# Attention sums in a graph network kernel: TensorE waits for a tabled count of weighted groups, and one-hots run four iterations ahead

**Trace summary.** The page is one execution under the profiler, slowest core; times in us unless marked ns, Lnnn a source line. Parts: engine busy times, 40 slices in busy tenths (PEclk is TensorE's granted clock), DMA queues, the critical chain, the costliest instruction groups (busy, mean ns, idle before and its releaser), DMA issues. The chain is left out here.

```text
span 6016.5 us, 106908 instructions
## 1 busy us (share of the span) xinstructions
PE 3699.8 (61%) x29332; PEld 3070.5 (51%) x29332; DVE 3610.2 (60%) x10962; ACT 1531.2 (25%) x3918; POOL 4144.0 (69%) x4416
## 2 busy tenths in 40 slices
PE   4765355566364344445555799999975864444556
PEld 2555355455353333445554577777754753344444
DVE  4699475699573235444554788888869952223235
ACT  0476000377100011000000455555540140000004
POOL 6677777377777746777776577777773447777772
PEclk8655698655596555555555899999987985555557
DMA  5687576488585544566772466666663732221221
GB/s 164 179 242 229 159 247 214 132 242 241 160 247 173 151 122 139 165 175 183 189 197 55 142 207 206 206 207 207 207 148 113 205 85 53 53 53 51 53 53 37
DMA packets 564739, 946.34 MB, mean 157 GB/s; under 512 B 122022, under 2 KB 225983, under 8 KB 563599
## 3 DMA queue, kind: packets, MB, share of 16 engines
q0 software_dynamic: 140576, 316.92, 21.1%
q1 hardware_dynamic: 263907, 405.95, 21.0%
q10 hardware_dynamic: 159712, 216.63, 11.7%
HBM read 705.34 MB, written 235.74 MB: 156 GB/s over the span
## 5 line engine op out<-in xcount | busy, mean ns | idle before, releaser
L256 POOL DMA_INDIRECT s_rows<-rel_tab,src_v x832 | 809.6, 973 | 272.5 <-issue 246.7
L256 POOL DMA_INDIRECT stash<-gat_tab,src_g x784 | 780.6, 996 | 251.8 <-issue 238.0
L256 POOL DMA_INDIRECT gcn_rows<-gcn_tab,src_g x784 | 751.9, 959 | 247.9 <-issue 236.2
L256 POOL DMA_INDIRECT ggn_rows<-ggn_tab,src_g x784 | 747.7, 954 | 248.3 <-issue 248.0
L256 POOL DMA_INDIRECT stash<-in_x,src_g x736 | 738.9, 1004 | 236.9 <-issue 223.1
L1595 PE MATMUL e_psb<-tmp,e_oh 128*128 x3328 | 553.4, 328 | 554.9 <-DVE e_oh L1566 459.3
L1595 PEld LDWEIGHTS e_psb<-tmp,e_oh 128*128 128x128 f32 x3328 | 495.7, 231 | 612.9 <-issue 612.8
L2108 PE MATMUL gcn_pso<-gcn_rows,gcn_oh 128*128 x1952 | 500.9, 438 | 484.1 <-SPq L965 396.4
L1940 PE MATMUL ggn_pso<-ggn_rows,ggn_oh 128*128 x1952 | 470.0, 417 | 492.2 <-SPq L965 486.1
L2108 PEld LDWEIGHTS gcn_pso<-gcn_rows,gcn_oh 128*128 128x128 f32 x1952 | 431.2, 325 | 510.2 <-issue 510.2
L1940 PEld LDWEIGHTS ggn_pso<-ggn_rows,ggn_oh 128*128 128x128 f32 x1952 | 405.8, 308 | 557.0 <-issue 557.0
(11 more groups left out here) (502 smaller groups left out, 8071.9 us busy)
## 6 DMA issues: line engine op xcount, KB each, us to landing
edge_v<-stash SPq DMA_DIRECT2D x392, 256.0 KB, 2.2
g_lo_rows<-lo_rows ACTq DMA_DIRECT2D x392, 256.0 KB
e_values<-edge_v SPq DMA_DIRECT2D x392, 256.0 KB, 4.2
oh_dram<-tmp ACTq DMA_DIRECT2D x208, 256.0 KB
s_oh<-oh_dram SPq DMA_DIRECT2D x208, 256.0 KB
edge_v<-acc SPq DMA_DIRECT2D x208, 256.0 KB
r_values<-edge_v SPq DMA_DIRECT2D x208, 256.0 KB, 3.0
tmp<-drel_rows ACTq DMA_DIRECT2D x208, 128.0 KB
```

The lines of the kernel that those rows point to most:

```text
L256: pool.indirect_dma_start(rows[:, t, :], None, tab[:, :], bass.IndirectOffsetOnAxis(ap=edges[:, t:t + 1], axis=0)).then_inc(s_land, 16)
```

**Starting point.**

| what | value |
|---|---|
| median of 3 executions | 6013.23 us (6009.44 to 6026.37) |
| profiled execution, its own time | 6018.44 us |
| span of its profile | 6016.5 us |
| busy: TensorE matmul / weight load | 3699.8 us (61%) / 3070.5 us (51%) |
| busy: VectorE, ScalarE, GpSimd | 3610.2 us (60%), 1531.2 us (25%), 4144.0 us (69%) |
| matmuls of the stage (both layers, L1595) | 553.4 us busy |
| VectorE's one-hots / weighting (L1566 / L1565) | 283.7 us / 268.5 us |

**Task.**

```python
def _gat_conv(h, src, dst, W, a_src, a_dst, bias):
    g = h @ W
    s = (g * a_src).sum(-1)
    d = (g * a_dst).sum(-1)
    e = jax.nn.leaky_relu(s[src] + d[dst], NEG_SLOPE)
    m = jax.ops.segment_max(e, dst, num_segments=N)
    ...
    ex = jnp.exp(e - m[dst])
    z = jax.ops.segment_sum(ex, dst, num_segments=N)
    alpha = ex / z[dst]
    out = jax.ops.segment_sum(g[src] * alpha[:, None], dst, num_segments=N)
    return out + bias
```

**Patch.** A table `need_row` is made once, in the stage that makes the other tables: for each iteration the number of groups that must be weighted, from the tile of its last visit. TensorE loads that number in each iteration and waits for it (`s_wv`), and waits for the one-hots of the iteration with a semaphore of their own (`s_oh`). VectorE makes the one-hots of four iterations first and then, after each group it weights, those of the iteration four further on, in a ring of 8 instead of 4. The weighted rows keep their 16 slots; their reuse waits for the same iteration of TensorE as before.

```diff
--- before.py
+++ after.py
@@ -53,6 +53,8 @@
 KEEP = 7
 WSLOTS = 16
 WCOLS = D + 3
+LEAD = 4
+AHEAD = LEAD + 4
 EARLY = 5
 KEPT_FIRST = 12
 KEPT_PREP = 32
@@ -134,6 +136,7 @@
         tm_v = sb(top, "tm_v", [P, VT])
         blkv_row = sb(top, "blkv_row", [1, VT], I32)
         bank_row = sb(top, "bank_row", [1, VT], I32)
+        need_row = sb(top, "need_row", [1, VT // GT], I32)
         ends_row = sb(top, "ends_row", [1, P], I32)
         pid = sb(top, "vt_pid", [P, 3])
         deg = sb(top, "deg", [P, NBP])
@@ -815,6 +818,8 @@
                     v.tensor_scalar(wslot_row[:, :], tile_i[:, :], WSLOTS * GT - 1, None, ALU.bitwise_and)
                     link(v.tensor_copy(blkv_row[:, :], blkb[0:1, :]))
                     v.tensor_scalar(bank_row[:, :], blkv_row[:, :], BANKS - 1, None, ALU.bitwise_and)
+                    link(v.tensor_scalar(need_row[:, :].unsqueeze(2), tile_i[:, :].rearrange("o (n t) -> o n t", t=GT)[:, :, GT - 1:GT], 2, None, ALU.arith_shift_right))
+                    link(v.tensor_scalar(need_row[:, :], need_row[:, :], 1, None, ALU.add))
                     link(v.tensor_scalar(viota[:, :], blkb[:, :], pid[:, 0:1], None, ALU.is_le))
                     v.tensor_reduce(ends_c[:, :], viota[:, :], AX, ALU.add).then_inc(s_ec, 1)
                     dve.wait_ge(s_tab, 2)
@@ -1513,7 +1518,7 @@
             live = GROUPS - first
             with phase() as st:
                 vr = sb(st, f"e{l}_values", [P, LOADED, GT, D])
-                oh = sb(st, f"e{l}_oh", [P, RING, GT, P])
+                oh = sb(st, f"e{l}_oh", [P, AHEAD, GT, P])
                 zero = sb(st, f"e{l}_zero", [P, WCOLS])
                 wv = tmp[:, :].rearrange("p (s w) -> p s w", w=WCOLS)
                 wv4 = wv.rearrange("p (g t) w -> p g t w", t=GT)
@@ -1522,6 +1527,7 @@
                 s_val = [sem(st, f"e{l}_val{k}") for k in range(LOADED)]
                 s_zero = sem(st, f"e{l}_zero_ready")
                 s_wv = sem(st, f"e{l}_weighted_ready")
+                s_oh = sem(st, f"e{l}_onehot_ready")
                 s_o = sem(st, f"e{l}_visits_added")
                 s_ev = sem(st, f"e{l}_banks_free")
                 s_tk = sem(st, f"e{l}_blocks_taken")
@@ -1554,47 +1560,53 @@
                     def _(dve):
                         v = nc.vector
 
-                        def step(i, k):
-                            n = i * WSLOTS + k
-                            if n >= RING:
-                                dve.wait_ge(s_o, i * (WSLOTS * GT) + (k + 1 - RING) * GT)
-                            if n < GROUPS:
-                                dve.wait_ge(s_val[k % LOADED], i * (WSLOTS // LOADED * 16) + (k // LOADED + 1) * 16)
-                                w = gx[:, :, bass.ds(n * GT, GT)]
-                                v.tensor_copy(wv4[:, k, :, D:WCOLS], w.rearrange("p h t -> p t h"))
-                                v.tensor_tensor(wv4[:, k, :, 0:D], vr[:, k % LOADED, :, :], w[:, 0, :].unsqueeze(2).to_broadcast([P, GT, D]), ALU.mult)
-                            v.tensor_tensor(oh[:, k % RING, :, :], iota[:, :].unsqueeze(1).to_broadcast([P, GT, P]),
-                                            drel_v[:, bass.ds(n * GT, GT)].unsqueeze(2).to_broadcast([P, GT, P]), ALU.is_equal).then_inc(s_wv, 1)
+                        def weighted(g):
+                            if g >= WSLOTS:
+                                dve.wait_ge(s_o, GT * (g - 3))
+                            k = g % WSLOTS
+                            dve.wait_ge(s_val[g % LOADED], g // LOADED * 16 + 16)
+                            w = gx[:, :, g * GT:(g + 1) * GT]
+                            v.tensor_copy(wv4[:, k, :, D:WCOLS], w.rearrange("p h t -> p t h"))
+                            v.tensor_tensor(wv4[:, k, :, 0:D], vr[:, g % LOADED, :, :], w[:, 0, :].unsqueeze(2).to_broadcast([P, GT, D]), ALU.mult).then_inc(s_wv, 1)
+
+                        def onehots(n):
+                            if n >= AHEAD:
+                                dve.wait_ge(s_o, GT * (n + 1 - AHEAD))
+                            v.tensor_tensor(oh[:, n % AHEAD, :, :], iota[:, :].unsqueeze(1).to_broadcast([P, GT, P]),
+                                            drel_v[:, n * GT:(n + 1) * GT].unsqueeze(2).to_broadcast([P, GT, P]), ALU.is_equal).then_inc(s_oh, 1)
 
                         v.memset(zero[:, :], 0.0).then_inc(s_zero, 1)
                         v.memset(acc[:, BLOCKS * D:NBP * D], 0.0)
                         v.memset(zx[:, BLOCKS * COLS:NBP * COLS], 0.0)
-                        for k in range(WSLOTS):
-                            step(0, k)
-                        for i in range(1, GROUPS // WSLOTS):
-                            for k in range(WSLOTS):
-                                step(i, k)
-                        for k in range(WSLOTS):
-                            step(GROUPS // WSLOTS, k)
+                        for n in range(LEAD):
+                            onehots(n)
+                        for g in range(GROUPS):
+                            weighted(g)
+                            if g + LEAD < ITERS:
+                                onehots(g + LEAD)
+                        for n in range(GROUPS + LEAD, ITERS):
+                            onehots(n)
                         dve.wait_ge(s_tk, BLOCKS)
                         finish(dve, None, s_fin, s_e)
 
                     @block.tensor
                     def _(pe):
-                        for i in range(0, ITERS // RING):
-                            for k in range(RING):
-                                n = i * RING + k
-                                if k % 2 == 0:
-                                    newest = pe.value_load(blkv_row[0:1, bass.ds(n * GT + (2 * GT - 1), 1)], min_val=0, max_val=BLOCKS - 1)
-                                    banks = several(mybir.EngineType.PE, bank_row[0:1, bass.ds(n * GT, 2 * GT)], BANKS - 1)
-                                    slots = several(mybir.EngineType.PE, wslot_row[0:1, bass.ds(n * GT, 2 * GT)], WSLOTS * GT - 1)
-                                    pe.wait_ge(s_ev, newest + 1)
-                                pe.wait_ge(s_wv, n + 1)
-                                for t in range(GT):
-                                    bank, slot = banks[k % 2 * GT + t], slots[k % 2 * GT + t]
-                                    nc.tensor.matmul(ps_b[:, bass.ds(bank, 1), 0:WCOLS].rearrange("p o d -> p (o d)"), oh[:, k, t, :],
-                                                     wv[:, bass.ds(slot, 1), :].rearrange("p o d -> p (o d)"),
-                                                     start=False, stop=True, skip_group_check=True).then_inc(s_o, 1)
+                        for n in range(ITERS):
+                            here = slice(n * GT, (n + 2) * GT)
+                            if n % 2 == 0:
+                                newest = pe.value_load(blkv_row[0:1, here.stop - 1:here.stop], min_val=0, max_val=BLOCKS - 1)
+                                banks = several(mybir.EngineType.PE, bank_row[0:1, here], BANKS - 1)
+                                slots = several(mybir.EngineType.PE, wslot_row[0:1, here], WSLOTS * GT - 1)
+                            need = pe.value_load(need_row[0:1, n:n + 1], min_val=1, max_val=GROUPS)
+                            pe.wait_ge(s_oh, n + 1)
+                            if n % 2 == 0:
+                                pe.wait_ge(s_ev, newest + 1)
+                            pe.wait_ge(s_wv, need)
+                            for t in range(GT):
+                                bank, slot = banks[n % 2 * GT + t], slots[n % 2 * GT + t]
+                                nc.tensor.matmul(ps_b[:, bass.ds(bank, 1), 0:WCOLS].rearrange("p o d -> p (o d)"), oh[:, n % AHEAD, t, :],
+                                                 wv[:, bass.ds(slot, 1), :].rearrange("p o d -> p (o d)"),
+                                                 start=False, stop=True, skip_group_check=True).then_inc(s_o, 1)
 
                     @block.scalar
                     def _(act):
```

**Outcome.** The kernel now needs 2.6% more time.

The changed kernel takes 6168.98 us (median of 4, 6163.39 to 6177.26) against 6014.90 us before (median of 4, taken beside it): a ratio of 1.0255, 95% interval 1.0235 to 1.0274. It is slower by 154 us where 10 us less was forecast.

A forecast was written before the change was run, and what follows sets the result against it. The prediction took GpSimd's gathers to bound both attention-sum stages, leaving only the tails to shrink. Its terms, -13.6 + 3.3 + 0.5 = -10 us, gave 6003 us, range 5990 to 6022.

The forecast's parts named there:

- Step 1: In both attention-sum stages GpSimd's gathers set the pace, 46.29 us busy of 60; only the tail behind the last gather can shrink.
- the forecast's own bound: In the dense stretch a TensorE pair of iterations must keep to 3.5 us: three groups in four gathers' 5.2 us.
- Step 2: One more TensorE register load per iteration in the tails: 0.15 us each, 11 iterations x 2 stages, 3.3 us added.
- way to slower: In the dense stretch, loads stalling TensorE's sequencer 0.5 us each make pairs 4.4 us, holding back gathers: near 6090 us; slower 0.13.
- The term for making the table: Making the table costs VectorE under 0.5 us, once.
- Step 3: Behind each stage's last gather eleven iterations remain instead of fifteen, two pairs fewer: 6.8 us less per stage, 13.6 in all.

**Why the prediction was wrong.**

**What the loss is.** The main cause is the load of one number into a TensorE register in each iteration. Added alone to the kernel before, with nothing using the number, it took the time to 6179.95 us (ratio 1.0265, interval 1.0246 to 1.0283); the whole change measured 6168.98 us (1.0255). With that load taken out of the changed kernel, the wait for a constant number of groups in its place and everything else kept, the time was 6025.02 us against 6018.98 us before (1.0008, interval 0.9999 to 1.0018).

**Step 1, gathers set the pace: right for before, and it broke.** The forecast read that GpSimd's gathers run without a wait, so that only the tail behind the last gather could change. They did, but with little to spare. In the dense stretch, where up to three groups of rows come back from memory for each one gathered, TensorE had to do a pair of iterations every 3.5 us by the forecast's own bound, and could do one in 3.39 us. With the loads a pair took 5.0 us there (24 iterations in 60 us). TensorE held up VectorE, VectorE the loads of rows (SyncE waited 333.8 us for it in the first stage, 59.9 before), these the stores behind them in one queue, and those the gathers' seven slots: the gathers waited 89.9 us in the first stage and 51.8 in the second for a slot, 0 before. An engine that looks idle beside the one that sets the pace can still be one load away from taking over.

**Step 2, the new load at 0.15 us: the step that failed.** The forecast took TensorE's gap of 1.33 us between pairs as the price of three loads and the register work, gave a new load a ninth of it, and charged that in the tails alone, 3.3 us in all. The gap is only the part that matmuls don't cover. Each load cost 0.73 us: (4.85 - 3.39) / 2 with the load alone added. Some 0.48 us of that was already in the trace of before, in the sequencer's records of a load of the same kind: 0.306 us for the load, 0.151 for its bounds, 0.018 for the assertion; what the other 0.25 us are stays open. Two loads for a pair at that recorded price make 3.39 + 0.95 = 4.34 us, over the 3.5 that the dense stretch allows. By the forecast's own way to slower that alone would have turned it. The term for making the table, under 0.5 us with no row behind it, was a little short as well: its two operations on VectorE took 0.34 and 0.26 us, which is too little to matter.

**Step 3, the tail four iterations shorter in both stages: right in number for the second, not for the first.** In the second stage eleven iterations remained behind the last groups in place of fifteen, as forecast. At 4.84 us a pair they took 26.9 us against 25.4, so the forecast 6.8 us less became 1.5 us more. In the first stage TensorE was still behind when the last gather started, with 18 iterations to do, and from there to the end it took 43.2 us against 34.2. With the needs of eight iterations fetched in one load, a pair was at 3.49 us and the tails were 5.8 and 5.9 us shorter, near the 6.8. But that kernel's total was 6019.93 us against 6018.98 (1.0002, interval 0.9993 to 1.0011): in its profile the first stage's gathers took 6.5 us longer, as much as that stage's tail had gained. Whether that is regular was not tried.

**The way to slower was named, with too small a price.** The forecast gave the chain of events that came (load, pair over 3.5 us, held stores, gathers out of slots) with 0.5 us for a load, a pair of 4.4 us and 6090 us, at a chance of 0.13 for slower. The load was 0.73 us, the pair 4.84 us and the time 6169.

**The clock is not the cause.** TensorE's matmuls of the stage were busy 150.8 us longer, and its granted clock in the dense stretch fell from 0.94 to 0.73. But in the changed kernel pairs at the upper level (granted 1.00) took 4.97 and 4.84 us and one at the lower (0.50) 4.84, start to start: what the matmuls gain at the upper level returns as a gap. The Trainium skill, Perfetto Trace Analysis, section Per-engine timelines, says that TensorE's end times are estimated and not observed, one more reason to measure from start to start.

**What to carry to other kernels.**

Before an instruction goes into an unrolled loop, sum the engine's sequencer records for one round (register loads, bounds, address operations, waits), not only the gap between its matmuls, and hold the sum against the pace that the loop must keep. A finer wait is worth its saved iterations only if fetching the number is cheaper than what it saves; several numbers in one load cost far less than one each. Where a busy time grows by just the loss, compare periods from start to start at both clock levels before the clock is blamed.

**What the runs showed of the hardware.**

A load of one number into a register of TensorE's sequencer took 0.30 us, of eight numbers at once 0.59 us, by this row of the changed kernel for the eight:

```profile
L974 PEldq TENSOR_LOAD <-wslot_row x208: 590/593/1388, 683.1 to 2367.9; - x104
```

With a bounded load of one number added to each iteration, an iteration was 0.73 us longer, of which 0.48 us is in records. The register operations at the matmuls' line took 74 ns each (1664 of them); with a column range that begins at 96 they were 3328, of 60 ns at the median. These records are the sequencer's (PEldq) and do not count as busy time of TensorE.
